# Cross attention and a gated mixture FFN: gate weights spread by transfers through main memory, attention in two banks, no filler products

**Profile.** One profiled execution on the slowest core, in us unless ns is written; L12 is line 12 of the kernel. 1 busy time (PEld: TensorE's weight loads), 2 busy tenths in 40 slices (PEclk: granted clock), 3 DMA queues, 4 the chain that ended last, 5 costly groups with the idle time before them and its releaser, 6 DMA issues. The chain is left out here.

```text
span 109.1 us, 2616 instructions; the slowest of 8 cores (108.4 to 109.2 us)
## 1 busy us (share of the span) xinstructions
PE 100.0 (92%) x932; PEld 82.7 (76%) x932; DVE 78.4 (72%) x188; ACT 62.4 (57%) x123; POOL 60.4 (55%) x70
## 2 busy tenths in 40 slices
PE   6999599998899988999998979999989999999990
PEld 6999478787688867879877638778677888888870
DVE  5546998786998669697898852899991766979111
ACT  0434717976477688799586255965566283546020
POOL 5370742689999898795910477074748185404000
PEclk9999999999999999999999999999999999999999
DMA  2536028144187879000000000000000000030003
GB/s 63 108 80 119 6 73 190 51 121 87 33 173 194 195 170 293 18 0 6 0 0 6 0 3 0 0 0 0 0 6 0 0 0 0 0 96 0 0 0 96
DMA packets 7844, 5.96 MB, mean 55 GB/s; under 512 B 1073, under 2 KB 7065, under 8 KB 7833
## 3 DMA queue, kind: packets, MB, share of 16 engines
q1 hardware_dynamic: 7236, 5.47, 20.1%
q10 hardware_dynamic: 597, 0.35, 1.7%
HBM read 3.08 MB, written 0.52 MB: 33 GB/s over the span
## 5 line engine op out<-in xcount | busy, mean ns | idle before, releaser
L467 POOL TENSOR_TENSOR hid_lo<-hid,hid_hi 128x512 fp32r<-128x512 f32 x14 | 18.1, 1303 | 21.6 <-ACT hid_hi L592 21.6
L333 POOL TENSOR_TENSOR kz<-qk_in,mask_s 112x1232 fp32r<-112x1232 f32 x7 | 15.7, 2261 | 4.6 <-DMA qk_in<-qk_part 4.6
L539 ACT ACTIVATE pT<-exp_ps 128x512 f32<-128x512 f32 (+1 forms) x24 | 13.4, 593 | 3.9 <-PE exp_ps L884 3.9
L669 DVE TENSOR_REDUCE mx<-score_ps 128x8 f32<-128x616 f32 x16 | 12.8, 798 | 1.9 <-PE score_ps L863 1.3
L592 ACT CAST hid_hi<-hid 128x512 fp32r<-128x512 f32 x16 | 9.9, 620 | 6.6 <-DVE hid L750 4.1
L884 PE MATMUL exp_ps<-qk_in,kz 112*128 112x128 f32 (+1 forms) x96 | 12.4, 265 | 0.0
L884 PEld LDWEIGHTS exp_ps<-qk_in,kz 112*128 112x128 f32 (+1 forms) x96 | 10.4, 169 | 2.2 <-issue 1.2
L675 DVE RECIPROCAL rden<-pv_ps 128x128 f32<-128x128 f32 x8 | 7.6, 954 | 4.4 <-PE pv_ps L899 4.4
L863 PE MATMUL score_ps<-kz,qk_in 96*128 96x308 f32 x32 | 8.3, 340 | 2.6 <-DVE qk_in L635 1.5
L779 PE MATMUL score_ps<-warm_s 128*128 128x128 f32 x34 | 7.5, 396 | 1.0 <-POOL warm_s L409 1.0
L779 PEld LDWEIGHTS score_ps<-warm_s 128*128 128x128 f32 x34 | 6.8, 298 | 1.1 <-POOL warm_s L409 1.0
(11 more groups left out here) (177 smaller groups left out, 261.5 us busy)
## 6 DMA issues: line engine op xcount, KB each, us to landing
qk_in<-qk_part SPq DMA_DIRECT2D x9, 128.0 KB, 3.3
qk_in<-qk_part SPq DMA_DIRECT2D x9, 77.0 KB, 2.9
win_f<-in_win SPq DMA_DIRECT2D x2, 288.0 KB, 4.3
vin_f<-in_vin SPq DMA_DIRECT2D x2, 288.0 KB, 5.7
wout_f<-in_wout SPq DMA_DIRECT2D x2, 288.0 KB, 6.0
x_s<-in_x SPq DMA_DIRECT2D x2, 128.0 KB, 2.7
x_s<-in_x SPq DMA_DIRECT2D x1, 256.0 KB, 4.5
out<-win_f SPq DMA_DIRECT2D x1, 256.0 KB, 2.3
```

The source lines that it names most:

```text
L333: return eng.tensor_tensor(kz[:, n % 4, :, :].rearrange("p u (l k) -> p u l k", l=QUART), qk_in[:, j, :, 2 * TOK + KEYS * i:2 * TOK + KEYS ...
L467: pool.tensor_tensor(hid_lo[:, s, :], hid[:, s, :], hid_hi[:, s, :].bitcast(F32), ALU.subtract).then_inc(pool_lo_ok, 1)
L539: act.activation(pT[rows, n % 2, 4 * c:4 * c + 4, :], exp_bank(i)[rows, :].rearrange("p (t q) -> p t q", t=4), ACT.Exp, scale=SCALE).then_ ...
L669: dve.tensor_reduce(mx[:, n, 8 * h:8 * h + 8].rearrange("p (u l) -> p u l", u=2), score_ps.rearrange("p (u c) -> p u c", u=2)[:, :, 0:QUAR ...
```

**Old kernel.**

- time, median of 3: 111.12 us (110.84 to 111.22)
- profiled execution, its own time: 111.17 us
- its span, slowest core: 109.2 us
- busy PE / weight load / DVE / ACT / POOL: 92% / 76% / 72% / 57% / 55% of the span
- `spread_comb`, 16 products of 128x512: busy by line 2.6 + 2.1 + 2.0 us
- `warm`, 34 matmul records of 128x128: 6.1 us busy
- `weigh` on DVE: 0.68 us each
- loads of 288 KB each: median 4.3, 5.7 and 6.0 us from issue to landing
- most that the transfers moved in one of 40 slices: 293 GB/s

**Computes.**

```python
# x (64,128,128), ctx (64,77,128), 16 heads of 8, 16 experts of 64, top 4
x = x + attention(layernorm(x), ctx)          # softmax(q k / sqrt 8) v, then w_out, b_out
xf = layernorm(x).reshape(T, d)
g = sigmoid(xf @ gate_w.T)
topv, topi = top_k(g, 4)
wn = topv / sum(topv)
combine = zeros_like(g).at[arange(T)[:, None], topi].add(wn)
hin = einsum('td,edh->eth', xf, e_win)
vin = einsum('td,edh->eth', xf, e_vin)
h = silu(hin) * vin * combine.T[:, :, None]
routed = einsum('eth,ehd->td', h, e_wout)
shared = silu(xf @ ws_in) * (xf @ vs_in) @ ws_out
x = x + shared + routed
```

**Patch.** The gate weights are turned once per group by one transpose instead of four, and copied to `combT` with 64 rows. SP stores them to a tensor in main memory and reads them back eight times a group, each read repeating one expert's row over 64 partitions: 8 tiles of 128x512 numbers. `weigh` now comes after `times_value` and multiplies the hidden tile by such a tile. `spread_comb`, the 0/1 matrix, and the split of the weights in two parts are gone. The items 2, 4 and 6 are attended in another bank than the rest. The products on zeros are gone, with the memsets they and the spreading needed. The four order lists are written anew.

```diff
+    spread_d = nc.dram_tensor("spread_d", (NG, EXPERTS, GROUP, TOK), F32).ap()
+        def attend_bank(n):
+            return (acc_ps if n in (2, 4, 6) else pv_ps)[:, :]
+        combT = sb("combT", [GROUP * EXPERTS, NG, TOK])
+        cw_own = sb("cw", [128, CW_OWN, FT])
+        def cw(k):
+            return cw_own[:, k, :] if k < CW_OWN else pT.rearrange("p s t q -> p (s t q)")[:, FT * (k - CW_OWN):FT * (k - CW_OWN) + FT]
...
+            for g in range(NG):
+                sp.wait_ge(combT_ok, g + 1)
+                sp.dma_start(spread_d[g].rearrange("e n t -> n e t"), combT[:, g, :]).then_inc(cw_out[g], 16)
+                sp.wait_ge(cw_out[g], 16)
+                for k in range(SHARED):
+                    if g:
+                        sp.wait_ge(gw_ok, k + 1)
+                    elif k == CW_OWN:
+                        sp.wait_ge(pv_mm, NB)
+                    rows = spread_d[g].rearrange("(k e) n t -> k e (n t)", e=2)[k].unsqueeze(1).to_broadcast([2, HID, FT])
+                    sp.dma_start(cw(k), rows).then_inc(cw_in[g][k], 16)
...
-                pool.memset(warm_s[:, :], 0.0).then_inc(warm_set, 1)
-            def preset_comb(n):
-                pool.memset(combT[:, :, :].bitcast(F32), 0.0).then_inc(comb_set, 1)
-                pool.wait_ge(mask_in, 16)
-                pool.tensor_copy(pick.rearrange(...), ...).then_inc(pick_ok, 1)
...
-                dve.tensor_copy(comb_parts[:, n, 0, :], comb[:, n, :]).then_inc(parts_ok, 1)
-                dve.tensor_tensor(comb_parts[:, n, 1, :], comb[:, n, :], comb_parts[:, n, 0, :].bitcast(F32), ALU.subtract).then_inc(parts_ok, 1)
...
-                dve.tensor_tensor(ga[:, s, :], (ga if q < SILU_FROM else th)[:, s, :], hin_bank(q), ALU.mult).then_inc(gw_ok, 1)
+            def weigh(q):
+                s = q % HBUF
+                dve.wait_ge(hv_ok, q + 1)
+                wait_weights(dve, q)
+                dve.tensor_tensor(hid[:, s, :], hid[:, s, :], cw(TILE_OF[q]), ALU.mult).then_inc(gw_ok, 1)
...
-            def warm(n):
-                pe.wait_ge(warm_set, 1)
-                pe.matmul(score_ps[:, 0:WARM], warm_s[:, :], warm_s[:, :], start=True, stop=True)
...
             def attend(n):
-                else:
-                    pe.wait_ge(x2_ok, n)
+                elif n == 1:
+                    pe.wait_ge(x2_ok, 1)
+                elif n == 2:
+                    pe.wait_ge(vz_ok, 7)
+                else:
+                    pe.wait_ge(x2_ok, n - 1)
...
             def turn_comb(g):
-                pe.wait_ge(parts_ok, 2 * g + 2)
-                for i in range(GROUP):
-                    last = pe.transpose(misc(g)[0:2 * EXPERTS, TOK * i:TOK * i + TOK],
-                                        comb_parts[:, GROUP * g + i].rearrange("p a e -> p (a e)").bitcast(F32), ident_s[:, :])
-                last.then_inc(combT_mm, 1)
+                pe.wait_ge(comb_ok, g + 1)
+                pe.transpose(comb_bank(g)[0:GROUP * EXPERTS, 0:TOK], comb[:, GROUP * g:GROUP * g + GROUP, :].rearrange("p n e -> p (n e)"),
+                             ident_s[:, :]).then_inc(combT_mm, 1)
-            def spread_comb(q):
-                k = TILE_OF[q]
-                wait_activated(pe, q)
-                pe.wait_ge(combT_ok, q // HT + 1)
-                pe.wait_ge(pick_ok, 1)
-                pe.matmul(hin_bank(q), pick[:, 128 * k:128 * k + 128], combT[:, q // HT, :], start=True, stop=True).then_inc(c_mm, 1)
```

```diff
-warm:9 turn_k:0 warm:10 warm:11 warm:12 project_k:0 project_k_direct:0 warm:13 turn_q:0
-warm:14 warm:15 warm:16 project_v:0 project_q_direct:0 project_q:0 project_v:1 turn_k:1 score:0
+turn_k:0 project_k:0 project_k_direct:0 turn_q:0 project_v:0 project_v:1 project_q:0 turn_k:1 project_q_direct:0
+project_k:1 project_v:2 project_v:3 score:0 turn_q:1 output_bias:0 project_q:1 score:1 turn_k:2
```

More of the change, by code:

```diff
@@ L47 @@
 LAST_SUM = (HT - 1, BY_TOKENS[0] - 1)
-WARM = 128
 ONE_PAIR, SILU_FROM = 3, 3
+DVE_NORM = 2
+CW_OWN = 2
 DVE_KEYS = (0,)
@@ L68 @@
[L68 to L79, removed]
@@ L80 @@
-hidden:17 down_tokens:16 down:12 down:13 down:14 down:15 down_tokens:17 turn_sum:17
+turn_k:0 project_k:0 project_k_direct:0 turn_q:0 project_v:0 project_v:1 project_q:0 turn_k:1 project_q_direct:0
+project_k:1 project_v:2 project_v:3 score:0 turn_q:1 output_bias:0 project_q:1 score:1 turn_k:2
+turn_max:0 project_k:2 score:2 project_v:4 shifted:0 shifted:1 shifted:2 score:3 project_v:5
+turn_q:2 attend:0 turn_max:1 turn_k:3 project_q:2 score:4 shifted:3 shifted:4 project_k:3
+project_out:0 score:5 shifted:5 turn_q:3 project_v:6 turn_max:2 score:6 project_v:7 shifted:6
@@ new lines @@
+shifted:7 project_q:3 score:7 shifted:8 attend:1 turn_max:3 score:8 attend:2 shifted:9
+score:9 shifted:10 project_out:1 shifted:11 score:10 turn_max:4 project_out:2 attend:3 shifted:12
+shifted:13 score:11 shifted:14 project_out:3 turn_max:5 score:12 attend:4 shifted:15 shifted:16
+score:13 turn_ffn:0 shifted:17 project_out:4 turn_max:6 score:14 attend:5 shifted:18 score:15
+shifted:19 turn_ffn:1 shifted:20 turn_max:7 project_out:5 gate:0 attend:6 shifted:21 shifted:22
+hidden:0 project_out:6 shifted:23 turn_comb:0 attend:7 hidden:1 project_out:7 down:0 turn_ffn:2
@@ L81 @@
+hidden:2 hidden:3 hidden:4 turn_ffn:3 hidden:5 gate:1 down:1 down:2 hidden:6
+hidden:7 hidden:8 down:3 turn_comb:1 hidden:9 hidden:10 down:4 hidden:11 down:5
+down:6 hidden:12 down:7 down:8 hidden:13 hidden:14 turn_sum:8 hidden:15 hidden:16
+down:9 down:10 down:11 down:12 hidden:17 down:13 down:14 down:15 down_tokens:16
+down_tokens:17 turn_sum:17
 """
 ACT_ORDER = """
-turned_k:0 high_k:0 high_k_direct:0 turned_q:0 high_q_direct:0 high_q:0 turned_k:1 high_k:1 maxima:0
-norm1:2 norm1:3 expo:0 expo:1 turned_q:1 expo:2 turned_k:2 maxima:1 high_q:1
@@ L86 @@
[L86 to L92, removed]
@@ L93 @@
-round_hidden:2 silu:5 round_hidden:3 silu:6 round_hidden:4 silu:7 round_hidden:5 silu:8 round_hidden:6
-comb_turned:1 silu:9 round_hidden:7 round_hidden:8 silu:10 silu:11 round_hidden:9 round_hidden:10 silu:12
-round_hidden:11 silu:13 silu:14 round_hidden:12 group_sum:8 silu:15 silu:16 round_hidden:13 round_hidden:14
+turned_k:0 high_k:0 high_k_direct:0 turned_q:0 high_q:0 turned_k:1 high_q_direct:0 high_k:1 norm1:2
+norm1:3 turned_q:1 high_q:1 turned_k:2 maxima:0 high_k:2 expo:0 expo:1 norm1:4
@@ new lines @@
+norm1:5 expo:2 turned_q:2 norm1:6 norm1:7 maxima:1 turned_k:3 high_q:2 expo:3
+expo:4 high_k:3 expo:5 turned_q:3 maxima:2 expo:6 expo:7 high_q:3 expo:8
+maxima:3 expo:9 expo:10 expo:11 maxima:4 split_high:0 expo:12 expo:13 norm2:0
+expo:14 norm2:1 maxima:5 split_high:1 expo:15 expo:16 ffn_in:0 expo:17 maxima:6
+split_high:2 norm2:2 norm2:3 expo:18 expo:19 ffn_in:1 expo:20 maxima:7 gate_exp:0
+norm2:4 norm2:5 expo:21 expo:22 tanh:0 expo:23 comb_turned:0 round_hidden:0 tanh:1
+ffn_in:2 tanh:2 norm2:6 norm2:7 round_hidden:1 ffn_in:3 round_hidden:2 gate_exp:1 silu:3
@@ L96 @@
+silu:4 silu:5 silu:6 round_hidden:3 silu:7 silu:8 round_hidden:4 comb_turned:1 silu:9
+round_hidden:5 round_hidden:6 round_hidden:7 silu:10 round_hidden:8 silu:11 silu:12 round_hidden:9 group_sum:8
+round_hidden:10 silu:13 round_hidden:11 silu:14 round_hidden:12 silu:15 silu:16 round_hidden:13 round_hidden:14
 round_hidden:15 silu:17 group_sum:17
@@ L100 @@
 preset:0 stats1:0 stats1:1 mean1:0 mean1:1 norm1:0 norm1:1 low_k:0 low_k_direct:0
[L101 to L109, removed]
+bias_rows:0 keys:0 stats1:2 stats1:3 mean1:2 mean1:3 low_q:0 values:0 values:1
+low_q_direct:0 low_k:1 values:2 maximum:0 output_bias:0 values:3 maximum:1 low_q:1 stats1:4
@@ new lines @@
+stats1:5 mean1:4 mean1:5 stats1:6 stats1:7 mean1:6 mean1:7 maximum:2 low_k:2
+values:4 maximum:3 values:5 one_over:0 normalise:0 maximum:4 low_q:2 residual1:0 maximum:5
+low_k:3 stats2:0 values:6 mean2:0 maximum:6 values:7 maximum:7 low_q:3 one_over:1
+maximum:8 normalise:1 one_over:2 maximum:9 residual1:1 normalise:2 stats2:1 maximum:10 residual1:2
+mean2:1 stats2:2 mean2:2 one_over:3 normalise:3 maximum:11 residual1:3 stats2:3 mean2:3
+maximum:12 one_over:4 normalise:4 maximum:13 residual1:4 stats2:4 mean2:4 maximum:14 one_over:5
@@ L110 @@
+maximum:15 normalise:5 residual1:5 stats2:5 mean2:5 gate_value:0 gate_top:0 gate_top:1 gate_top:2
 gate_top:3 one_over:6 gate_best:0 normalise:6 gate_rest:0 gate_rest:1 gate_rest:2 gate_rest:3 gate_comb:0
 residual1:6 gated:0 stats2:6 times_value:0 mean2:6 one_over:7 normalise:7 gated:1 residual1:7
-stats2:7 mean2:7 weigh:1 times_value:1 gated:2 weigh:2 gate_value:1 times_value:2 gate_top:4
-gate_top:5 weigh:3 gate_top:6 times_value:3 gate_top:7 weigh:4 gate_best:1 times_value:4 gate_rest:4
-gate_rest:5 weigh:5 gate_rest:6 times_value:5 gate_rest:7 weigh:6 gate_comb:1 times_value:6 weigh:7
@@ L115 @@
-weigh:8 times_value:7 times_value:8 weigh:9 weigh:10 times_value:9 times_value:10 weigh:11 times_value:11
-weigh:12 times_value:12 weigh:13 times_value:13 weigh:14 times_value:14 residual2:8 weigh:15 times_value:15
```

(145 more changed lines are left out.)

5 lines of the change are left out of this document (removed).

**After the run.** The edit cost 45.8% of the run time.

The changed kernel takes 161.89 us (median of 4 runs, 160.83 to 162.97) beside 111.03 us before. The ratio is 1.458, with a 95% interval of 1.445 to 1.470: slower by 46%. The span of the profiled execution is 159.8 us on its slowest core, and 155.8 us on the fastest of the eight, so every core shows the same.

A forecast was written before the change was run, and what follows sets the result against it. The prediction took PE to bound the FFN. From 111.1 us it took off 4.6 for PE work and added 0.4 for reads and round trips and 0.6 for the front: 107.5 us, range 105.3 to 110.4.

The forecast's parts named there:

- a low clock in the front: Strongest slower case: clock low through the first 24 us, about 4 us lost, ending at about 112.5 us; chance of slower 0.12.
- the overlap of what the change adds: In the FFN, 16 reads of 256 KB and two round trips, each perhaps 5 us, mostly hidden; 0.4 us charged.
- The clock in the front: Without filler, first projections stretch about 1 to 2 us; new order and second attention bank return part; 0.6 us net charged.
- The saving on PE: In the FFN, 16 spreading products removed save 3.7 us and fewer turns of the weights 0.9 us, together 4.6 us.
- DVE's split: DVE's split of the weights, about 0.4 us, ends earlier; only the second group's wait on PE feels that.
- the FFN's path to be PE's alone: In the FFN, PE binds, busy for all of 84 to 104 us; the chain that ended last runs through PE.
- DVE's products to stay as long as they were: DVE keeps as many products of 512 columns; busy 8.8 of 12 us, leaving room for pieces some 10% closer.

**Why the prediction was wrong.**

The forecast was 107.5 us with a range of 105.3 to 110.4; the kernel took 161.89 us. The direction and the size both missed. The one way to a slower kernel that the prediction named, a low clock in the front, did not happen either.

**The main cause.** Every tile of gate weights is fetched by one read whose pattern begins with the two experts, each then repeated over 64 partitions. Such a read moved 50 GB/s, with a mean transfer share (busy share of the core's 16 transfer engines) of 0.13, which is 2 of 16 engines: two packets of 2 KB were under way at a time, each for 84 ns. A tile took 5.27 us, so 16 tiles take 84 us, and the reads ran from 58.9 to 150.3 us. The FFN before took about 52 us from the turn of the first group's weights to the end. So `weigh`, the DVE product that needs the tile, waited 60.7 us for tiles. With each tile read as two transfers whose patterns begin with 64 rows, and nothing else altered in bytes, waits or orders (called the mended kernel below), the same bytes moved at 177 GB/s over a window of 12 us, with the same 84 ns for a packet but 8 to 13 of them under way most of the time; the waits were 0.5 us and the kernel took 106.58 us. The difference, 161.89 - 106.58 = 55.3 us, is the cost of the shape of the reads. With the two-row pattern kept but 128 different rows read, the kernel still took 159.85 us; with the pattern kept and half the bytes, 121.35 us.

The Trainium skill states this in "DMA: Bandwidth & Descriptors", section "Why a DMA increments its semaphore by 16 and not by 1": the number of engines that carry a transfer is the largest up to 16 that divides the slowest dimension longer than 1 of both patterns. By that rule, the changed kernel's reads get 2 engines and the reads of 64 rows get 16, and the traces agree: a share of 0.13 and two packets under way for the first, and a share of 0.58 with 177 GB/s over a window for the second.

**The step that failed** was the overlap of what the change adds: "16 reads of 256 KB and two round trips", put at "each perhaps 5 us" and taken as mostly hidden, for a charge of 0.4 us, because the order put several pieces ahead. The 5 us came true for a single read (5.27 us), but as its share of one stream and not as a delay that reads spend side by side. The step judged when the first tile would arrive, and not at which rate the rest follow. The prediction gives no rate; the nearest loads of before, 288 KB with landings of 4.3 to 6.0 us, did overlap (slices reached 293 GB/s), and they have another shape. The order of work can hide a latency of a few us, as the mended kernel shows; it can't hide a stream of at least 84 us beneath 52 us of work.

**The clock in the front** was charged with up to 2 us lost and 0.6 us net, on the idea that without the products on zeros the granted clock would stay low. The loss did not come. Without them the clock was 1.00 in each window of the first 60 us, on all eight cores, in the changed kernel and in the mended one. Before, with them, it fell to a mean of 0.86 between 12 and 24 us on cores 4 and 5 alone. The other six kept 1.00 there, as this row of core 6 shows (columns as in the windows above: busy of PE, PEld, DVE, ACT and POOL, clock, transfer share, GB/s):

```profile
12.00:24.00 12.00, 10.38 (x115) 8.74 (x114) 10.41 (x31) 7.62 (x18) 7.54 (x15) 1.00 0.36 93
```

The spans of cores 4 and 5 were 109.1 and 109.2 us beside 108.4 to 109.1 us on the others, so no cost of the dip can be seen in them. In the mended kernel the first group's weights are turned at 56.17 us on the slowest core, where they were turned at 57.50 us before, so the front gained about 1.3 us there (1.9 us by the medians of eight cores, 57.43 and 55.58 us). What gave it was not taken apart: the missing filler, the order, the second bank, or the missing split of the weights, for which PE had stood idle 0.42 us just ahead of the turn. Nor was it tried which of them took the dip of the clock away on the two cores.

**The saving on PE** was forecast as 4.6 us, from 16 spreading products at 0.23 us and six turns fewer. (The 0.4 us of DVE's split, which the prediction says the second group feels, are not in that sum.) Most of it was there, but hidden under the slow reads. In the mended kernel the rest of the span, after the turn, is 104.5 - 56.2 = 48.3 us beside 109.2 - 57.5 = 51.7 us before: 3.4 us less, where 4.6 less the charge of 0.4 gives 4.2. Beside the mended kernel's 106.58 us the sum of 107.5 us is 0.9 us off, and part of that nearness is luck, as two misses offset each other: the front gained 1.3 us where a loss of 0.6 was put, and the FFN gave 3.4 us where 4.2 was put.

The prediction also took the FFN's path to be PE's alone, and DVE's products to stay as long as they were. Neither held. Before, the chain that ended last runs through DVE from 75.0 us until the second group's weights are turned at 79.26 us. In the mended kernel it runs through DVE again, nearly all the way from 72.2 to 80.4 us, and single `weigh` products take up to 1.79 us where they took 0.69 us at most. Start, duration and what, before and in the mended kernel:

```profile
78.98 0.24 DVE comb_parts L729
```

```profile
78.01 1.78 DVE hid L768
```

**The low clock** that was feared did come, but in the FFN and as a result. Where PE waited for tiles the granted clock fell to 0.50, the lower of the two levels (1.2 of 2.4 GHz), for all of the window from 120 to 132 us on the slowest core, and for most of it on the others (0.50 to 0.54). It shows in four of the products that come last, with a hidden tile among their inputs, in the chain of the kernel after and in that of before:

```profile
153.17 0.85 PE pv_ps L997 x4
```

```profile
104.01 0.44 PE pv_ps L989 x4
```

The same four take 0.85 us instead of 0.44. The last 20 products on the chain, after the last tile, take 6.0 us (151.1 to 157.1 us) where they take 2.7 us in the mended kernel, so this adds about 3 us. It isn't the cause: on the slowest core the clock was at 1.00 until 72 us, when `weigh` was already waiting for tiles.

**What to carry to other kernels.**

Before a transfer is counted as hidden, work out its rate as well as its latency: the sum of all its bytes at the rate of a transfer of that same shape, against the work above it. A pattern that begins with a short dimension (here two experts, then a repeat over 64 partitions) should be split so that each transfer begins with many rows. In a profile the sign is a flat transfer share near a small number of sixteenths, beside engines that all wait for one another behind one load.

**What the runs showed of the hardware beyond that.**

**A long queue of slow reads also delays what comes after it.** SP's issue instruction itself took 5.15 us where reads were queued, and a store of 32 KB behind them took 14.60 us instead of 2.12. Half of the store's 64 packets of 512 bytes went out at 94 to 96 us, and the other half only at 104 us, when the last packet of the queued reads was through. With half the bytes in each read, the same store took 6.0 us.

**DVE and POOL slow each other when both read only SBUF.** (`hid`, `cw` and `pT` lie in SBUF and the tiles named `_ps` in PSUM, the two on-chip memories.) Before, `weigh` had one input in PSUM and took 0.67 to 0.69 us in every instance. Now both its inputs lie in SBUF. In the mended kernel, where POOL makes low parts at the same time, the products of line 768 (DVE) and 489 (POOL) show (count, ns minimum/median/maximum):

```profile
L768 DVE TENSOR_TENSOR hid<-hid,pT x12: 674/868/1787, 71.5 to 96.0; 128x512 f32<-128x512 f32 x12
```

```profile
L489 POOL TENSOR_TENSOR hid_lo<-hid,hid_hi x14: 1271/1658/1840, 58.1 to 93.1; 128x512 fp32r<-128x512 f32 x14
```

POOL's product had a median of 1.29 us before. In the changed kernel, where POOL always had to wait for `weigh` and they seldom overlapped, `weigh` took 0.69 us. And DVE's other product, with an input in PSUM, stayed at 0.68 us amid the slow ones:

```profile
79.71 0.68 DVE L760 SCALAR_TENSOR_TENSOR hid<-xln,qk_ps 128x512 f32<-128x512 f32 x1
80.42 1.05 DVE L768 TENSOR_TENSOR hid<-hid,pT 128x512 f32<-128x512 f32 x1
```

The slow products can't be laid to the transfers: three that took 4.09 us together began at 75.69 us, while no read ran until 79 us, and in the changed kernel `weigh` took 0.69 us while they ran all the time. Between 84 and 96 us DVE was busy for 11.96 of 12 us, from 8.81 before; the eight `weigh` products there took 7.8 us, where at 0.68 us each they would take 5.4. The slowing agrees with the Trainium skill's "SBUF — State Buffer", section "SBUF: two separate sides", by which DVE with two SBUF inputs and GpSimd reading SBUF hold a shared port in turn. The slowing may be where the missing 0.8 us in the FFN went, as the chain runs through these slow products between 75.8 and 79.8 us; no run here took it apart.
